# Shift matmuls of 512 columns, a TensorE program without a loop, and x1 transposes ahead of the wait for OT_lo

**Profile.** One profiled execution on the slowest core, in us unless ns is written; L12 is line 12 of the kernel. 1 busy time (PEld: TensorE's weight loads), 2 busy tenths in 40 slices (PEclk: granted clock), 3 DMA queues, 4 the chain that ended last, 5 costly groups with the idle time before them and its releaser, 6 DMA issues.

```text
span 958.1 us, 32582 instructions
## 1 busy us (share of the span) xinstructions
PE 915.3 (96%) x13396; PEld 816.6 (85%) x13396; DVE 699.1 (73%) x1333; ACT 615.4 (64%) x1385; POOL 693.0 (72%) x546
## 2 busy tenths in 40 slices
PE   5799999999999999999999999999999999999884
PEld 5689888888889888889988888988888888888774
DVE  3456877787787787777777787778778778777654
ACT  4466666766667666666666666667666766666552
POOL 1267787777778777778778778777777877777753
PEclk9799999999999999999999999999999999999996
DMA  4011101221211221210222121122111022111101
GB/s 165 23 46 57 60 29 57 66 66 55 66 38 38 66 66 55 66 62 15 66 66 66 55 66 34 42 66 66 55 66 53 24 66 66 59 61 34 32 28 35
DMA packets 33291, 52.57 MB, mean 55 GB/s; under 512 B 2928, under 2 KB 20848, under 8 KB 33264
## 3 DMA queue, kind: packets, MB, share of 16 engines
q1 hardware_dynamic: 33264, 52.19, 16.7%
HBM read 35.40 MB, written 16.78 MB: 54 GB/s over the span
## 4 chain that ended last, share of the span: by engine, by line
PE 90%; DVE 6%; issue 2%; ACT 2%; DMA 0%; POOL 0%; SPq 0%; DVEq 0%
PE f_ps L321 39%; PE a_ps L466 9%; PE s_ps L400 7%; PE s_ps L419 6%; PE o_ps L440 6%; PE f_ps L366 5%; PE a_ps L443 5%; PE a_ps L460 3%; PE s_ps L416 3%; PE f_ps L350 2%; DVE neg_max L784 2%; PE f_ps L357 2%; DVE OT_lo L803 2%; PE s_ps L406 1%; DVE probs L810 1%
## 5 line engine op out<-in xcount | busy, mean ns | idle before, releaser
L979 POOL TENSOR_TENSOR probs<-probs,adj_clip 128x512 f32<-128x512 f32 x252 | 335.0, 1362 | 178.6 <-ACT probs L609 178.6
L784 DVE TENSOR_REDUCE neg_max<-s_ps 128x4 f32<-128x512 f32 x256 | 160.7, 681 | 24.0 <-PE s_ps L400 24.0
L609 ACT ACTIVATE probs<-s_ps 128x512 f32<-128x512 f32 x256 | 135.7, 603 | 40.5 <-PE s_ps L419 40.5
L440 PE MATMUL o_ps<-probs,V 128*32 128x128 f32 x2048 | 105.6, 278 | 5.4 <-DVE scaled L843 2.9
L777 DVE SCALAR_TENSOR_TENSOR x1T<-f_ps,cols,xT_in 128x512 f32<-128x512 f32 x64 | 47.7, 746 | 81.8 <-PE f_ps L366 81.8
L443 PE MATMUL a_ps<-probs,ones 128*32 128x128 f32 x2048 | 104.0, 274 | 0.0
L419 PE MATMUL s_ps<-QT,KT 32*128 32x128 f32 x2048 | 93.3, 296 | 0.0
L819 DVE BATCH_NORM_STATS2 stats<-a_ps 128x6 f32<-128x256 f32 x124 | 47.0, 421 | 58.0 <-PE a_ps L466 58.0
L803 DVE TENSOR_TENSOR OT_lo<-OT,OT_hi 128x512 fp32r<-128x512 f32 x64 | 69.0, 1078 | 27.7 <-ACT OT_hi L586 27.1
L995 POOL TENSOR_TENSOR out_gamma<-scaled,rows 128x512 f32<-128x512 f32 x63 | 81.4, 1293 | 10.6 <-POOL out_sb L1001 3.2
L957 POOL TENSOR_TENSOR xT_lo<-xT_in,xT_hi 128x512 fp32r<-128x512 f32 x62 | 83.3, 1370 | 5.9 <-ACT xT_hi L556 5.9
(11 more groups left out here) (124 smaller groups left out, 2724.0 us busy)
## 6 DMA issues: line engine op xcount, KB each, us to landing
xT_in<-in_xT SPq DMA_DIRECT2D x32, 512.0 KB, 4.5
out<-out_sb SPq DMA_DIRECT2D x63, 256.0 KB, 2.2
adj_in<-in_adj SPq DMA_DIRECT2D x32, 256.0 KB, 2.9
adjT_in<-in_adjT SPq DMA_DIRECT2D x32, 256.0 KB, 2.8
w_in<-in_wT SPq DMA_DIRECT2D x1, 1024.0 KB, 8.1
fcw_nat<-in_fc_w SPq DMA_DIRECT2D x1, 256.0 KB, 2.8
fcw_in<-in_fc_wT SPq DMA_DIRECT2D x1, 256.0 KB, 4.1
rows<-in_row_vectors SPq DMA_DIRECT2D x1, 256.0 KB, 8.8
```

What stands on the lines that cost most here:

```text
L440: mm(o_ps[r * DK:(r + 1) * DK, n], V[:, S * p + s, f0:f0 + DK], probs[:, r, s, o, :], start=True, stop=True)
L609: fn(probs[:, r, :, :, :], s_ps[r][:, :], ACT.Exp).then_inc(exp_ready, 1)
L784: v.tensor_reduce(neg_max[:, r, :], s_ps[r][:, :].rearrange("p (j n) -> p j n", j=S * C), AX_X, ALU.max, negate=True).then_inc(max_ready, 1)
L979: g_.tensor_tensor(probs[:, r, :, :, :], probs[:, r, :, :, :], adj_clip[:, S * p:S * (p + 1), :].unsqueeze(2).to_broadcast([P, S, C, N]), ...
```

**Old kernel.**

- time, median of 3 runs: 958.73 us (957.06 to 959.85)
- profiled execution, its own time: 959.93 us
- its span: 958.1 us
- PE busy: 915.3 us (96%), 13396 matmul records
- weight loads (PEld): 816.6 us (85%)
- DVE busy: 699.1 us (73%)
- ACT busy: 615.4 us (64%)
- POOL busy: 693.0 us (72%)
- chain that ended last, by engine: PE 90%; DVE 6%; issue 2%; ACT 2%

**Reference program.**

```python
# layer 0, one attention head
feat = x @ fc_w.T + fc_b                        # (128, 128, 256)
logits = (feat @ q_w.T + q_b) + swap(feat @ k_w.T + k_b)
masked = logits + (1 - adj) * -1e9
masked = where(masked >= 0, masked, 0.01 * masked)
x1 = softmax(masked) @ feat + x
# layer 1, H = 8 heads of DK = 32
q, k, v = (split_heads(x1 @ W.T + b) for W, b in (q, k, v))
logits = q @ k.T / sqrt(32) + log(clip(adj, 1e-8))[:, None]
out = merge_heads(softmax(logits) @ v) @ Wo.T + bo
result = layer_norm(x1 + out) * gamma + beta
```

**Modification.**

1. The selection matmuls of 128 columns (16 in a stage) become four of 512 columns, one for each row quarter. The stationary operand is now all ones; the moving one is `shiftsT` spread over four column blocks, each multiplied by a per-partition selection column. VectorE makes it in one 128x512 pass out of PSUM; ScalarE's 128x128 copy is gone.
2. TensorE's program is written out for all iterations; the other engines keep their loop.
3. In `project_out` the x1 transposes wait for `OT_ready` (VectorE has read the attended values), and the wait for `OT_split` (OT_lo is there) comes behind them.
4. On VectorE, `lower_OT(t-1, 1)` now comes ahead of `clip_adj(t)`.

```diff
-        select = sbr("select", 4, P)
+        ones_r = sbr("ones_r", P)
...
-        shiftsT = sbr("shiftsT", N)
+        shiftsT = sbr("shiftsT", S * C, N)
...
-        def over_slots(eng, iteration):
+        def over_slots(eng, iteration, straight=False):
+            if straight:
+                for t in range(T + 2):
+                    iteration(Group(t // 2, t % 2))
+                return
...
             def shifted_scores(k, p):
                 pe.wait_ge(shiftsT_ready, nth(k, p) + 1)
+                for r in range(R):
+                    q = slice(r * DK, (r + 1) * DK)
+                    mm(s_ps[r][:, :], ones_r[q, :], shiftsT[q, :, :], start=True, stop=False)
                 for s in range(S):
                     for o in range(C):
                         j = s * C + o
                         for r in range(R):
                             q = slice(r * DK, (r + 1) * DK)
-                            mm(s_ps[r][:, j * N:(j + 1) * N], select[q, j, :], shiftsT[q, :], start=True, stop=False)
-                        for r in range(R):
-                            q = slice(r * DK, (r + 1) * DK)
                             last = mm(s_ps[r][:, j * N:(j + 1) * N], KT[q, o, S * p + s, :], QT[q, o, S * p + s, :],
-                                      start=False, stop=True)
+                                      start=False, stop=(j == S * C - 1))
...
                 pe.wait_ge(residT_ready, C * (k.n + 1))
-                pe.wait_ge(OT_split, nth(k, p) + 1)
+                pe.wait_ge(OT_ready, nth(k, p) + 1)
                 for s in range(S):
                     for c in range(C):
                         mm(y_ps[:, s * D + c * P:s * D + (c + 1) * P], residT[k.parity][:, c, S * p + s, :], ident[:, :],
                            start=(s + c == 0), stop=False, is_transpose=True)
+                pe.wait_ge(OT_split, nth(k, p) + 1)
...
-            over_slots(pe, iteration)
+            over_slots(pe, iteration, straight=True)
...
-            def copy_shiftsT(k, p):
-                act.wait_ge(shiftsT_filled, nth(k, p) + 1)
-                fn(shiftsT[:, :], s_ps[0][:, 0:N], ACT.Copy).then_inc(shiftsT_ready, 1)
...
+            def spread_shiftsT(k, p):
+                dve.wait_ge(shiftsT_filled, nth(k, p) + 1)
+                v.tensor_tensor(shiftsT[:, :, :], s_ps[0][:, 0:N].unsqueeze(1).to_broadcast([P, S * C, N]),
+                                select_col[:, :].unsqueeze(2).to_broadcast([P, S * C, N]), ALU.mult).then_inc(shiftsT_ready, 1)
...
             def iteration(t):
+                if (t + -1).exists():
+                    spread_shiftsT(t + -1, 1)
                 if (t + 1).exists():
                     make_logits(t + 1)
...
                     normalise(t + -1, 1)
                 if t.exists():
+                    spread_shiftsT(t, 0)
+                if (t + -1).exists():
+                    lower_OT(t + -1, 1)
+                if t.exists():
                     clip_adj(t)
-                if (t + -1).exists():
-                    lower_OT(t + -1, 1)
```

More of the change, by code:

```diff
@@ L628, in iteration @@
                 if (t + -1).exists():
-                    copy_shiftsT(t + -1, 1)
                     invert_sums(t + -1, 0)
@@ L660, in iteration @@
                     copy_attenT(t + 1)
-                if t.exists():
-                    copy_shiftsT(t, 0)
                 if (t + -1).exists():
@@ L873, in iteration @@
                 if t.exists():
-                    clip_adj(t)
+                    spread_shiftsT(t, 0)
                 if (t + -1).exists():
                     lower_OT(t + -1, 1)
+                if t.exists():
+                    clip_adj(t)
                 if (t + 1).exists():
@@ L913, in _ @@
                             AX_XY, ALU.add).then_inc(select_step, 1)
-            dve.wait_ge(select_step, 2)
-            v.tensor_copy(select[:, :, :], select_col[:, :].unsqueeze(2).to_broadcast([P, S * C, P])).then_inc(weights_split, 1)
+            v.tensor_copy(ones_r[:, :], ones[:, 0:1].to_broadcast([P, P])).then_inc(weights_split, 1)
             lower_first(xT_parts[0], xT_in[0], xT_hi_ready)
```

**Outcome.** Change in run time: -1.8%.

The changed kernel takes 942.39 us (median of 4 runs, 941.22 to 944.56) where the kernel before takes 958.65 us beside it. The ratio is 0.9823 with a 95% interval of 0.9804 to 0.9842: 16.3 us less. The profiled execution's span is 940.4 us, and the mean granted TensorE clock is 0.985 of full speed after against 0.983 before.

The account below looks back on a forecast made before the run. The prediction took TensorE, busy for 96% of the span, to bound the kernel. Its terms summed as 958.7 - 1 (wide matmuls) - 8 (loop) - 9 (x1 transposes) + 4 (VectorE's pass), about 945 us, range 935 to 954.

Parts of the forecast that it names:

- The loop: TensorE's back edges: K projection starts 0.65 us after the shift transpose, 0.09 without an edge; fourteen edges, 8 us off.
- The wide matmuls: Stage of shifted scores: 1.36 us becomes 1.35 with row quarters side by side; 0.01 us by 64 stages, 1 us off.
- The x1 transposes: Second pair of each group: transposes fit into TensorE's 0.38 us wait for OT_lo; 0.3 us by 31, 9 us off.
- The cost of VectorE's pass: Spreading on VectorE, about 0.69 us, just fits before the shifted scores; 0.07 us by 64 allowed, 4 us added.
- The feared case: Spread shifts 0.6 us late in 64 stages, wide matmuls one after another: 1024 us; any slower result had chance 0.05.

**Why the prediction was right, and where its steps were not.**

The main cause of the 16.3 us: four wide matmuls in place of sixteen narrow ones make each stage of shifted scores 0.22 us shorter, and TensorE's loop had cost 0.60 us at each of 13 back edges. The wide form alone took the kernel from 959.69 to 948.78 us, the straight program alone to 951.91, and the x1 transposes moved alone only to 957.46. The forecast of 945 us was within 3 us of the measured 942.39, and that was luck in good part: of its four terms only the loop's was right. The wide matmuls gained far more than forecast and the x1 transposes far less, and the 4 us set aside for VectorE's pass went to another wait.

- **The loop: right.** The forecast was 14 edges at 0.56 us, 8 us. With the program written out and nothing else changed, 7.8 us came off, all of it at the 13 former edges (16.30 to 15.69 us for the stretch from a group's second shift transpose to the next group's first) and nothing elsewhere (15.71 both times).

- **The wide matmuls: mis-sized.** The forecast put the old stage at 1.36 us, the new one at 1.35, and the gain at 1 us in all. The new stage was right in sum: it takes 1.32 to 1.33 us. The scores follow 0.33 us behind the start of the four wide matmuls, where four in a row would need 0.96 at the 0.24 us spacing of 512-column matmuls, so the four row quarters do run side by side. The Trainium skill, "TensorE: Matmul & The Clock Gate", section "Measured speedup vs the span model", gives 3.07 times for four such tiles; this trace's 0.96 against 0.33 is 2.9 times, which agrees. The old stage was too small in the forecast. It had been closed with the 0.19 us that separate rounds, but the next matmul that uses the whole array starts 0.37 us after the last eight, so the stage takes 1.54 us. The 1.11 us that the forecast used for the scores alone ran up to such a matmul (447.73 to 448.84 in the trace of before), so the two stages were closed in two ways. Against that same 1.11 us the selection cost 0.43 us a stage before, not 0.25, and costs 0.21 after. The difference of 0.22 us in 64 stages is 14 us gross, not 1. Half of it is plain in the single records: a set of four narrow matmuls, one on each quarter, takes 0.11 us, so four sets take 0.45 where one wide set takes 0.33. Where the other 0.1 us lies is open.

- **The x1 transposes: wrong.** The forecast took the 0.38 us ahead of them for pure waiting and booked 9 us. First, with a stage of 1.54 us only 0.21 of the 1.75 us from its start to the transposes was waiting. Second, and more important, that stretch (from a group's first shift transpose to its second) was not TensorE's to shorten. TensorE came to the second shift transpose when VectorE's shifts were barely ready. With the transposes ahead and nothing else changed, the wait for the shifts grew from 2.9 to 6.9 us in total over 750 us of the trace, and the stretch stayed at 12.33 us against 12.36. The gain was 1.5 us by the ratio.

- **What set that stretch.** In the changed kernel's trace VectorE's small subtraction for the shifts starts at 445.57 us, just after GpSimd's pass that adds beta (445.53), lasts 1.30 us for 16 elements a partition, and ends at 446.87, just after that pass (446.83). In the first pair of a group the same instruction takes 0.39 to 0.49 us in the middle of the kernel, and ends in nearly every group 0.03 to 0.04 us after a pass of GpSimd; in the last group no GpSimd pass runs beside it, and it takes 0.17 us. The Trainium skill, "SBUF — State Buffer", section "SBUF: two separate sides", calls the pair of ports that VectorE and GpSimd share an exclusive lock, which a VectorE operation with two SBUF inputs and a GpSimd operation that reads SBUF hold against each other for a whole instruction; by that rule the trace agrees. The beta pass itself stands behind GpSimd's masks, which start when exp has the shifted scores, and the lower part of x1. So only a shorter stage moved this chain, and it moved the stretch by the same 0.2 us (12.36 to 12.14). With the subtraction left out of the changed kernel the stretch fell to 11.95 us.

- **The cost of VectorE's pass: not seen, and a wait that the forecast had not named stood in its place.** The forecast allowed 4 us for shifted scores that wait for the spreading, which takes 0.69 us as assumed. They did not: from the second shift transpose to the shifted scores it is 1.64 us before and 1.66 after (groups without a back edge), and from the first 1.16 both times (441.96 to 443.12 and 434.78 to 435.94). What gave time back was ScalarE's copy of K. It stands behind the copy of the upper part of the attended values (OT_hi), that behind VectorE's normalising pass, and that behind the logits, which wait for a pass of GpSimd; and the first Q projection needs the bank that this copy frees. The copy starts 3.78 us after the second shift transpose with or without the spreading (both kernels written out, groups that never had an edge). What changed is TensorE, which comes 0.22 us sooner and now waits. With that copy moved ahead of OT_hi the changed kernel took 937.01 us (0.9777 of before, against 0.9823), and both stretches were then shorter than before by the whole 0.22 us (12.13 against 12.36 us, and 15.49 against 15.71). That leaves nothing for the spreading to have cost. The wait cost 4 to 5 us, as much as the forecast had set aside for something else.

- **Why removing one wait showed nothing.** Without the subtraction the kernel took 941.75 us, since the K copy kept its time and its wait grew from 7.3 to 14.0 us in total over 750 us of the trace. With both removed it took 930.13 us, 7 us less than with the K copy moved alone. The wait for the shifts had to go together with the one for K behind it before it showed; the one for K showed alone.

The feared case, four wide matmuls one after another and the spread shifts 0.6 us late in every stage, did not come.

**What to carry to other kernels.**

Measure a stage from its first instruction to the first one of the next stage that uses the engine in another way, in a place where nothing waits; the spacing inside the stage leaves out how it ends. Before booking a removed wait as gain, look at the next wait of the same engine: if its releaser finishes at nearly the moment at which the engine arrives, the gain ends there. And before booking a shorter stage in full, look at what the same engine needs next: the K copy had ended 0.23 us ahead of its reader and showed in no list of waits, and it took back half of that stage's 0.22 us or more as soon as TensorE came sooner.

**What the runs showed of the hardware beyond that.**

- A back edge of TensorE's loop cost 0.60 us, of which 0.33 us stand as issue ahead of the first projection's matmul. Written out and otherwise unchanged, the kernel fetched 1.74 MB of instructions instead of 0.33 MB, in 106 packets instead of 20, and no stretch became longer by it (15.71 us both ways where there was no edge).
- Four fp32r matmuls of 128 columns, one on each row quarter, took 0.11 us in a run of such sets, like a set of score instructions: an old round of four selections and eight score instructions, three sets, took 0.335 us. Four of 512 columns took 0.33 us, where four narrow sets take 0.45.
- A VectorE instruction of 16 elements a partition took between 0.17 and 1.32 us in the changed kernel, depending on where in a GpSimd pass it started. The 0.17 us are close to the shortest VectorE instruction of that trace (0.15 us), and 1.3 us is as long as GpSimd's own 512-element pass.
